# Layer 1's running sums for tiles 1 and 2: the factor one read from the row decays' PSUM bank, not from SBUF

## The diff under test

The constant `one` in SBUF goes. For tiles 1 and 2 VectorE writes the value one into one column of the row decays' bank once the unit's last scan has read it, waits for that write, and the running sum takes its factor from there. ScalarE's next row decays, which overwrite that bank, wait for the sum too. Tile 0's sums take their factor from bank 2 as before.

```diff
+def after(m):
+    j, n = UNITS1[m]
+    return (j + 1, SUMS1[n // 2 - 2]) if n in (4, 6, 8, 10) and j + 1 < J else None
...
-        one = sb("one", [P, 1])
...
                     if m > 0:
                         act.wait_ge(S["scan1"], at("scan1", (*UNITS1[m - 1], 3), b))
+                        if after(m - 1) is not None:
+                            act.wait_ge(S["cs"], at("cs", after(m - 1), b))
                     nc.scalar.activation(whole(DECAY_ROWS), delta1[:, j, :], ACT.Exp,
...
-                def sum_of_steps(j, q):
+                def sum_of_steps(j, q, m=None):
+                    if j > 0:
+                        dve.wait_ge(S["scan1"], at("scan1", (*UNITS1[m], Q - 1), b))
+                        nc.vector.memset(bank[:, DECAY_ROWS, 0:1], 1.0).then_inc(S["ones"], note("ones", (j, q)))
+                        dve.wait_ge(S["ones"], at("ones", (j, q), b))
...
-                    ones = bank[:, HSUM, 0:1] if j == 0 else one[:, :]
+                    ones = bank[:, DECAY_ROWS if j else HSUM, 0:1]
                     nc.vector.tensor_tensor_scan(dst, ones.broadcast_to([P, T]), src, 0.0,
                                                  ALU.mult, ALU.add).then_inc(S["cs"], note("cs", (j, q)))
...
-                    if n in (4, 6, 8, 10) and j + 1 < J:
-                        sum_of_steps(j + 1, SUMS1[n // 2 - 2])
+                    if after(m) is not None:
+                        sum_of_steps(*after(m), m)
```

More of the change, by code:

```diff
@@ L697, in _ @@
             pe.wait_ge(loaded, 16 * LOADS)
-            pe.wait_ge(setup, 9)
+            pe.wait_ge(setup, 8)
             free[0] = free[1] = None
@@ L1008, in _ @@
             nc.scalar.activation(a1[:, :], a1[:, :], ACT.Exp).then_inc(exp_a, 1)
-            act.wait_ge(setup, 9)
+            act.wait_ge(setup, 8)
             group_norm(0, 0)
@@ L1391, in _ @@
             dve.wait_ge(loaded, 16 * LOADS)
-            nc.vector.memset(one[:, :], 1.0).then_inc(setup, 1)
             nc.vector.tensor_copy(pick_row[:, :], pick_f[:, :]).then_inc(setup, 1)
@@ L1395, in _ @@
             nc.vector.tensor_scalar(minus_two[:, :], pick_f[:, :], -1.0, None, ALU.mult).then_inc(setup, 1)
-            dve.wait_ge(setup, 4)
+            dve.wait_ge(setup, 3)
             nc.vector.memset(minus_two[32:64, :], 0.0).then_inc(setup, 1)
@@ L1402, in _ @@
             nc.vector.tensor_scalar(a1[:, :], a1[:, :], -1.0, None, ALU.mult).then_inc(setup, 1)
-            dve.wait_ge(setup, 9)
+            dve.wait_ge(setup, 8)
             channel_stats(0, 0, 0)
```

## The computation

```python
def _ssm_scan(u, W_x, W_dt, b_dt, A_log, D_param):
    x_dbl = u @ W_x
    dt = x_dbl[..., :DT_RANK]
    B_mat = x_dbl[..., DT_RANK:DT_RANK + D_STATE]
    C_mat = x_dbl[..., DT_RANK + D_STATE:]
    dt = jax.nn.softplus(dt @ W_dt + b_dt)
    A = -jnp.exp(A_log)
    log_dA = jnp.einsum('bld,dn->bldn', dt, A)
    dB_u = jnp.einsum('bld,bln->bldn', dt, B_mat) * u[..., None]
    log_decay = jnp.cumsum(log_dA, axis=1)
    decay = jnp.exp(log_decay)
    h = decay * jnp.cumsum(dB_u / (decay + 1e-12), axis=1)
    y = jnp.einsum('bldn,bln->bld', h, C_mat)
    return y + u * D_param

y1 = scan(s1); y2 = scan(s2)[:, ::-1]      # rows, forwards and backwards
y3 = scan(s3); y4 = scan(s4)[:, ::-1]      # columns, forwards and backwards
y = y1 + y2 + y3 + y4
```

## Where the time went without the edit

| what | before |
|---|---|
| median of 3 runs | 15642.82 us (15638.57 to 15650.55) |
| span of the profiled execution | 15638.3 us |
| PE busy | 12948.2 us, 83% |
| DVE (VectorE) busy | 14604.3 us, 93% |
| ACT (ScalarE) busy | 8897.0 us, 57% |
| POOL (GpSimd) busy | 13820.4 us, 88% |

### Its profile

How to read it: one execution, slowest core, us unless ns; L and a number is a source line. 1 busy time by engine, 2 the same in 40 slices (tenths; PEclk the granted TensorE clock), 3 DMA queues, 4 the chain that set the end, 5 groups by cost and what they waited for, 6 DMA issues and landing times.

```text
span 15638.3 us, 128313 instructions
## 1 busy us (share of the span) xinstructions
PE 12948.2 (83%) x42560; PEld 7615.4 (49%) x42560; DVE 14604.3 (93%) x8593; ACT 8897.0 (57%) x8571; POOL 13820.4 (88%) x5892
## 2 busy tenths in 40 slices
PE   7887888878888788887888878888788887888878
PEld 4553355533555335553355533555335553355533
DVE  8998989989899899998999989999899998999988
ACT  4455745457454674556744567445674456744567
POOL 7997979979799798997989978899788997889978
PEclk8999999999999999999999999999999999999999
DMA  5662256622566225662256622566225662256622
GB/s 180 211 214 104 86 180 213 211 101 86 185 212 211 100 84 187 214 210 98 82 193 212 210 95 81 193 213 213 93 78 199 213 211 92 76 200 213 211 87 77
DMA packets 696921, 2473.06 MB, mean 158 GB/s; under 512 B 79292, under 2 KB 101064, under 8 KB 696264
## 3 DMA queue, kind: packets, MB, share of 16 engines
q1 hardware_dynamic: 696264, 2464.85, 45.9%
HBM read 2448.81 MB, written 15.73 MB: 158 GB/s over the span
## 4 chain that ended last, share of the span: by engine, by line
POOL 47%; issue 18%; DVE 13%; PE 11%; DMA 7%; ACT 3%; DVEq 0%; POOLq 0%; SPq 0%; ACTq 0%
POOL room L1043 24%; POOL room L1086 7%; DMA room<-bc_rows 7%; POOL room L1052 5%; POOL room L1078 4%; POOL room L1089 4%; DVE room L1279 4%; DVE room L1212 3%; PE bank L621 3%; POOL room L1033 3%; DVE room L1220 3%; PE bank L556 2%; PE bank L407 2%; DVE u L1169 1%; DVE room L1299 1%
## 5 line engine op out<-in xcount | busy, mean ns | idle before, releaser
L1043 POOL TENSOR_TENSOR room<-room 128x1024 f32<-128x1024 f32 x3072 | 7161.8, 2369 | 0.6
L1212 DVE TENSOR_TENSOR_SCAN room<-bank,room 128x1024 f32<-128x1024 f32 x3072 | 6936.5, 2278 | 75.7 <-POOL room L1043 71.7
L556 PE MATMUL bank<-room,identity 128*128 128x256 f32 x24576 | 5985.2, 389 | 188.5 <-DVE room L1220 188.5
L556 PEld LDWEIGHTS bank<-room,identity 128*128 128x128 f32 x24576 | 4758.9, 195 | 1333.5 <-DVE room L1220 269.6
L825 ACT ACTIVATE bank<-room,a 128x1024 f32<-128x1024 f32 x3072 | 3411.3, 1115 | 3273.9 <-DVE room L1212 3258.4
L621 PE MATMUL bank<-room,identity 128*128 128x512 f32 x6144 | 3011.5, 641 | 860.8 <-DVE room L1299 728.4
L1279 DVE TENSOR_TENSOR_SCAN room<-bank,room 128x1024 f32<-128x1024 f32 x1536 | 3431.5, 2274 | 54.1 <-POOL room L1086 33.6
L1220 DVE TENSOR_TENSOR room<-room,bank 128x1024 f32<-128x1024 f32 x2304 | 2764.1, 1200 | 387.3 <-PE bank L526 374.1
L621 PEld LDWEIGHTS bank<-room,identity 128*128 128x128 f32 x6144 | 1204.8, 204 | 2667.3 <-issue 1257.2
L1086 POOL TENSOR_TENSOR room<-room 128x1024 f32<-128x1024 f32 x768 | 2224.3, 2919 | 56.2 <-ACT room L908 26.7
L1052 POOL TENSOR_TENSOR room<-room 128x1024 f32<-128x1024 f32 x768 | 1817.1, 2366 | 344.1 <-DVE room L1212 343.0
(11 more groups left out here) (115 smaller groups left out, 8767.1 us busy)
## 6 DMA issues: line engine op xcount, KB each, us to landing
room<-bc_rows SPq DMA_DIRECT2D x4608, 512.0 KB, 4.4
wx<-in_w_x SPq DMA_DIRECT2D x65, 162.0 KB
bc_rows<-xdbl SPq DMA_DIRECT2D x72, 128.0 KB, 5.3
pictures<-in_x SPq DMA_DIRECT2D x8, 768.0 KB, 10.9
out_x<-pictures SPq DMA_DIRECT2D x8, 768.0 KB, 7.2
win<-in_w_in SPq DMA_DIRECT2D x16, 288.0 KB, 6.1
room<-in_w_in SPq DMA_DIRECT2D x16, 288.0 KB, 5.0
room<-in_w_out SPq DMA_DIRECT2D x16, 288.0 KB, 5.6
```

The source lines that it names most:

```text
L556: ins = nc.tensor.matmul(dst[line][part], identity[:, :], src[line][part], start=(i == 0 and n == 0 and line == 0), stop=(n == N - 1 and l ...
L1043: nc.gpsimd.tensor_tensor(source0[:, g % SOURCES, :], du0[:, j, :], b_ring0[:, g % BROWS, :], ALU.mult).then_inc(S["source"], note("source ...
L1212: nc.vector.tensor_tensor_scan(run(state0[:, g % STATES, :]), run(whole(DECAY0[g % 2])), run(source0[:, g % SOURCES, :]), 0.0, ALU.mult, A ...
```

## Forecast, written ahead of the run

The prediction took VectorE to bound the kernel where the change acts: 85.2 us saved on 64 sums, less 12.8 us for memset and waits, leaves 72 us. It forecast 15571 us, range 15548 to 15602.

## On the chip

Run time stayed within half a per cent, down by 0.33%.

| | before | after |
|---|---|---|
| median | 15644.38 us (15628.97 to 15650.55, 6 runs) | 15594.50 us (15578.51 to 15596.64, 6 runs) |
| ratio to before | | 0.9967, 95% interval 0.9955 to 0.9978 |
| span of the profiled execution | 15638.3 us | 15587.1 us |

The account below looks back on a forecast made before the run.

Parts of the forecast that it names:

- The saving of each sum: Layer 1's 64 sums: 1332 ns less each, 85.2 us in all, less 0.2 us each (12.8 us) for memset and waits.
- Who set the pace before: Inside layer 1, VectorE was taken to set the pace, busy 49.90 of 50 us, with GpSimd at 49.69.
- GpSimd's relief: GpSimd products beside layer 1's sums: some 2 us less per sum, giving nothing more but keeping GpSimd from becoming the limit.
- ScalarE's later row decays hidden: Row decays start some 2.4 us later behind each sum; expected hidden, their reader coming over 5 us after the sum.
- The whole: The whole kernel: 15571 us, 0.46% less, range 15548 to 15602; faster by over 0.2% given 0.91.

## Review

### Why the prediction was right, and where its account was wrong

**Main cause.** The kernel got 0.33% faster (ratio 0.9967, interval 0.9955 to 0.9978; on another chip 0.9955, interval 0.9941 to 0.9968) because 64 running sums on VectorE no longer read both inputs from SBUF. Before, such a sum and GpSimd's products shut each other out, in all 64 cases. The sum that started at 1525.01 us took 4.24 us and ended 2.15 us behind the end of the GpSimd product then running (1527.10), and GpSimd's next product, started at 1527.07, took 4.32 us instead of 2.36. That cost VectorE 1.32 us and GpSimd 2.0 us for each sum, and GpSimd, which set the pace, never caught up. After, the sum takes 2.29 us and GpSimd's product beside it its normal time. Tiles 0 and 1 of layer 1 became 61.6 us shorter over 8 pictures, layer 1 with the stretch behind it 68.8. The Trainium skill, page "SBUF — State Buffer", section "Who interferes with whom", states that a VectorE instruction with two SBUF inputs contends with a GpSimd one that reads SBUF, one blocking the other outright, and that one with at most one SBUF input, outside the two-port modes, doesn't. These traces agree: 4.24 and 4.32 us in turn with both inputs in SBUF, 2.29 and 2.36 where the sum has one.

**The saving of each sum: right.** The forecast was 1332 ns less for the sum, 0.2 us paid for the write and its waits, so 1.13 us. Measured from start to next start a sum went from 3.53 us to 2.21, and the write and waits cost 0.25 us (0.09 the write until the sum starts, 0.16 the wait ahead of it): 1.07 us, 68.3 us in all. The overhead was under-sized by 0.05 us a sum, 3 us; the forecast's own parts (59 ns for the write, 0.04 us idle for each of two waits, 0.06 us of overlap lost twice) already add up to 0.26, and it took 0.2. Small waits in the two tiles, most of them ahead of VectorE's weighing of the unit before, took 7 us back, and tile 2 and the stretch behind the layer gave 7. That stretch became 0.6 to 0.7 us a picture shorter in every kernel whose sums read the factor from PSUM and hardly with the synchronisation alone (0.1 us); by which path was not settled.

**Who set the pace before: wrong.** The prediction read VectorE's 49.90 busy of 50 us as "VectorE sets the pace" where the change acts and held GpSimd's relief to add nothing. With the write and the waits alone added, factor still in SBUF, VectorE got 0.25 us more to do at each sum, and the time did not move beyond its interval (15639.6 against 15636.3 us, ratio 1.0002; tiles 0 and 1 unchanged within 0.1 us over 8 pictures). VectorE's busy time held some 1.3 us of waiting for GpSimd in each sum. The pace was GpSimd's: three quarters of the chain of work that ended last in tiles 0 and 1 of the first picture (76%) were its products and 6% VectorE's work, and its products of layer 1 took 127 us more than they do now. In the changed kernel the chain from 1450 to 1560 us holds no work of GpSimd and goes over VectorE and TensorE by turns. The other half of the forecast's step failed with it: GpSimd's relief was not a safeguard that adds nothing, but a condition of the gain. With VectorE's short sums kept but 2.09 us of work given to GpSimd at each (134 us), 55 of the 68.8 us were lost again (15626.3 us, 0.9994). With 1.26 us given to VectorE instead, all of the gain was lost (15660.5 us, 1.0014). The gain needed both reliefs. Its size is VectorE's, because GpSimd was relieved by more than was needed: of its 127 us it now spends 57 on waits that it did not have before (54.6 for VectorE, 2.2 for ScalarE's gates).

That the number came out although the pace was read wrong is in part luck. VectorE's records lay nearly without a gap both before, when they held the waiting, and after, when they held work alone (49.90 and 49.68 of 50 us); so the time lost about what the records lost. The same sum would have given 72 us also for the run with more GpSimd work, whose sums are just as short, and layer 1 gained 13 there.

**ScalarE's later row decays hidden: right.** They start behind the sum now, and in the changed kernel VectorE waits for them at no scan, as they are read two scans and a weighing later. GpSimd waits 2.2 us in all for gates where it did not before, and it has slack. The run with only the synchronisation added shows no cost either.

**The whole: in range, 23 us above the forecast.** Three of the missing 23 us are the under-sized overhead; the other 20 are not in the changed code. Layer 0's scans took 12.2 us more and the stretch between the layers 7.4, and the prediction had no term for either. Of layer 0, units during which TensorE's granted clock was full (2.4 GHz) took the same time in all eight traces (0 to 1.7 us over their usual pitch, of nearly 9800); the difference is all in units during which it was at its lower level, 1.2 GHz. The same changed kernel on another chip took 15558.8 us, 76 us less than the kernel before there, with layer 0's scans 30.0 us shorter than in its first profile and tiles 0 and 1 within 1.2 us. Leaving the old four bytes allocated changed nothing (15554.4 beside 15558.8 us). So the gain of the change itself is about 69 us (70 in that second profile); the unchanged stretches took 19.6 us more than in the kernel before in the first profile and 19.5 us less in the second, most of it in layer 0's units under the low clock. What moves the low clock from unit to unit, and whether it also makes the 7.4 us between the layers, was not settled.

### What to carry to other kernels

Busy time is not work: if an instruction's duration varies widely (2.5 to 4.3 us here) for one form, look at what the other engine ran when it started and ended, and count the wait on both sides. Where a VectorE instruction with both inputs in SBUF runs beside GpSimd's products, an operand that can come from PSUM frees both engines; reading only a broadcast column from there was enough here, at 0.25 us for writing it freshly. For a gain of half a per cent compare stages cut at the same instructions: the changed stage repeated within 1.2 us here, while unchanged ones wandered by 30.

### What the runs showed of the hardware

- Delaying the start of a blocked instruction cost nothing: 0.25 us more ahead of each of 64 sums left the time at a ratio of 1.0002, as the sum ended 2.15 us after GpSimd's product either way.
- A sum whose two inputs lie in SBUF is blocked by a GpSimd product and blocks the next one even though one input is a single broadcast column: 2.5 to 4.3 us, 3.60 on average, against 2.29 with the column in PSUM, and 4.3 us and more for the GpSimd product behind it. The wait is counted as busy time on both engines.
- A low granted clock cost time only where VectorE had TensorE to wait for: in layer 0 it was mostly 1.65 us at units behind a projection (5.2 us for 3.5), and none at about half of the units that it fell on.
- The write of one element in each partition of PSUM takes 59 ns, and it with its two waits holds VectorE 0.25 us.
